# Reciprocal roots as a power on POOL, one activation table on ScalarE

**Profiler page.** The page is one execution under the profiler, slowest core; times in us unless marked ns, Lnnn a source line. Parts: engine busy times, 40 slices in busy tenths (PEclk is TensorE's granted clock), DMA queues, the critical chain, the costliest instruction groups (busy, mean ns, idle before and its releaser), DMA issues.

```text
span 147.4 us, 2274 instructions
## 1 busy us (share of the span) xinstructions
PE 108.9 (74%) x752; PEld 92.1 (63%) x752; DVE 113.3 (77%) x210; ACT 90.1 (61%) x180; POOL 108.3 (73%) x113
## 2 busy tenths in 40 slices
PE   0453995579996991999962599478999697399920
PEld 0343995247774991999851599235777596399910
DVE  0596279979999198569998549988999659658993
ACT  3010369999999876345552049998999894934400
POOL 4974968699999967648950763969999994838850
PEclk9999999999999998579999559969999999959985
DMA  5999003967000000000000000699300000000554
GB/s 124 352 357 382 6 0 72 212 145 149 0 0 7 0 0 0 0 0 0 4 0 0 0 0 0 147 144 211 73 0 4 2 0 0 0 4 0 213 198 157
DMA packets 20695, 10.93 MB, mean 74 GB/s; under 512 B 17323, under 2 KB 17579, under 8 KB 20684
## 3 DMA queue, kind: packets, MB, share of 16 engines
q1 hardware_dynamic: 20352, 10.49, 26.2%
q10 hardware_dynamic: 332, 0.30, 0.7%
HBM read 4.50 MB, written 2.10 MB: 45 GB/s over the span
## 4 chain that ended last, share of the span: by engine, by line
DVE 50%; PE 16%; issue 10%; ACT 10%; POOL 6%; DMA 4%; SPq 1%; POOLq 0%; DVEq 0%
DVE ab L640 20%; PE ps L405 7%; DVE ps L703 6%; DVE ss L621 5%; DVE bn L596 5%; DVE zn L630 4%; PE ps L429 4%; DMA xt<-in_xc 4%; POOL zt L330 3%; POOL zn L337 2%; ACT sig L522 2%; ACT hl L516 2%; PE ps L441 2%; DVE xa L710 2%; ACT L563 2%
## 5 line engine op out<-in xcount | busy, mean ns | idle before, releaser
L419 PE MATMUL ps<-w_pair,zt 128*128 128x320 f16 x256 | 37.9, 305 | 7.5 <-DMA zt<-hl 4.0
L419 PEld LDWEIGHTS ps<-w_pair,zt 128*128 128x128 f16 x256 | 24.6, 99 | 20.5 <-issue 11.2
L640 DVE TENSOR_TENSOR ab<-ps,sig 128x256 f32<-128x256 f32 x64 | 34.7, 608 | 2.1 <-ACT sig L522 2.0
L522 ACT ACTIVATE sig<-ps 128x384 f32<-128x384 f32 x64 | 30.8, 492 | 3.3 <-PE ps L419 0.8
L300 POOL TENSOR_TENSOR hl<-zn,hl 128x496 f16<-128x496 f32 x16 | 17.9, 1132 | 8.8 <-ACT hl L516 8.7
L405 PE MATMUL ps<-cst,y 128*128 128x128 f32 x128 | 20.4, 339 | 3.4 <-DVE y L616 3.4
L337 POOL TENSOR_TENSOR zn<-sig,zt 128x512 f32<-128x512 f32 x16 | 16.5, 1048 | 8.1 <-DVE zt L693 6.2
L405 PEld LDWEIGHTS ps<-cst,y 128*128 128x128 f32 x128 | 20.1, 253 | 3.5 <-issue 1.8
L317 POOL TENSOR_TENSOR xa<-xa,gb 128x512 f32<-128x512 f32 x16 | 21.1, 1319 | 1.3
L311 POOL TENSOR_TENSOR gb<-sig,b_out 128x512 f32<-128x512 f32 x16 | 20.4, 1275 | 0.0
L453 PE MATMUL ps<-w_out,zn 128*128 128x128 f32 x128 | 20.0, 307 | 0.4 <-ACT zn L546 0.2
(11 more groups left out here) (64 smaller groups left out, 140.8 us busy)
## 6 DMA issues: line engine op xcount, KB each, us to landing
xt<-in_xc SPq DMA_DIRECT2D x8, 256.0 KB, 5.3
xa<-in_x SPq DMA_DIRECT2D x8, 256.0 KB, 6.6
out<-xa SPq DMA_DIRECT2D x8, 256.0 KB, 2.0
zt<-hl SPq DMA_TRANSPOSE x16, 2.8
cst<-in_consts ACTq DMA_DIRECT2D x1, 131.0 KB, 4.4
raw<-in_weights ACTq DMA_DIRECT2D x1, 100.0 KB
cst<-in_consts ACTq DMA_DIRECT2D x1, 64.0 KB, 4.9
```

The source lines that it names most:

```text
L419: mm = nc.tensor.matmul(ps[:, pj_bank(g) + i, 0:2 * PROJ], zt[:, p // 2, :], w_pair[:, L, part].rearrange("r b w -> r (b w)"), start=(part ...
L522: nc.scalar.activation(sig[:, p[0]:p[-1] + 1, :].rearrange("q (n b) w -> q n b w", b=2), src[:, :, :, 0:GATES], ACT.Sigmoid).then_inc(s_si ...
L640: nc.vector.tensor_tensor(dst, src[:, :, :, GATES:PROJ], gate, ALU.mult).then_inc(s_ab, 1)
```

**Old kernel.**

| before | |
|---|---|
| median of 3 runs | 148.5 us |
| profiled execution, its time | 149.19 us |
| its span | 147.4 us |
| VectorE (DVE) busy | 113.3 us (77%) |
| TensorE (PE) busy | 108.9 us (74%) |
| GpSimd (POOL) busy | 108.3 us (73%) |
| ScalarE (ACT) busy | 90.1 us (61%) |
| mean granted TensorE clock | 0.915 |
| share of VectorE in the chain that ended last | 50% |
| five ACT_TABLE_LOADs, each | 1283 ns |

**Computes.**

```python
def triangle(z, ...):
    zn = layer_norm(z, ln_in_g, ln_in_b)            # over 32 channels, eps 1e-5
    a = sigmoid(zn @ W_ag + b_ag) * (zn @ W_ap + b_ap)
    b = sigmoid(zn @ W_bg + b_bg) * (zn @ W_bp + b_bp)
    g = sigmoid(zn @ W_g + b_g)
    tri = einsum('ikc,jkc->ijc', a, b)
    return g * (layer_norm(tri, ln_out_g, ln_out_b) @ W_z + b_z)

x = x + triangle(group_norm(x), *weights_0)         # group_norm: (x - mean) / sqrt(var + 1e-5), per channel
x = x + triangle(group_norm(x), *weights_1)
```

**Modification.** Every reciprocal root becomes one POOL instruction, `tensor_tensor` with `ALU.pow` and a tile of -0.5: one element per partition for the group norm, 16 for each LayerNorm step, and 16 and then 112 after the triangle (the 112 after the first gate scaling). ScalarE's roots, VectorE's reciprocals and the dummy activations that loaded the tables go. Epsilon enters the group norm by a second matmul that accumulates in PSUM, and the LayerNorm by a 33rd column of `sq` that holds it. The group norm is now a subtraction and a product, with three of its eight steps on VectorE instead of two. POOL's low part runs three steps behind its power, and the folded weights of the second layer are made at the end of the first.

```diff
-NORM_DVE = 2
+NORM_DVE = 3
 NORM_LAG = 2
-STD_LAG = 1
 HIGH_LAG, HIGH_FIRST = 3, 5
+LOW_LAG = 3
...
+        eps_row = sb("eps_row", [N, 4])
+        expo = sb("expo", [N, N])
...
-        sq = sb("sq", [N, 2, BANK])
+        sq = sb("sq", [N, 2, P1, C + 1])
...
+            nc.gpsimd.memset(eps_row[:, 0:2], 0.0).then_inc(s_eps, 1)
+            nc.gpsimd.memset(eps_row[:, 2:3], EPS).then_inc(s_eps, 1)
+            nc.gpsimd.memset(eps_row[:, 3:4], 0.0).then_inc(s_eps, 1)
+            nc.gpsimd.memset(expo[:, :], -0.5).then_inc(s_expo, 1)
+            nc.gpsimd.memset(sq[:, :, :, C:C + 1], EPS).then_inc(s_sq_eps, 1)
...
+            def gn_rstd(L):
+                if L == 0:
+                    pool.wait_ge(s_expo, 1)
+                pool.wait_ge(s_gvar, L + 1)
+                nc.gpsimd.tensor_tensor(gn_small[:, 2:3], gn_small[:, 1:2], expo[:, 0:1], ALU.pow).then_inc(s_gscale, 1)
+
             def group_norm(L, k):
                 if k == NORM_DVE:
-                    pool.wait_ge(s_gn, L + 1)
-                nc.gpsimd.tensor_scalar(y[:, step_cols(k)], xt[:, step_cols(k)], gn_small[:, 2:3], gn_small[:, 3:4],
-                                        ALU.mult, ALU.add).then_inc(s_y_pool, 1)
+                    pool.wait_ge(s_gscale, L + 1)
+                    pool.wait_ge(s_gmean, L + 1)
+                nc.gpsimd.tensor_scalar(y[:, step_cols(k)], xt[:, step_cols(k)], gn_small[:, 0:1], gn_small[:, 2:3],
+                                        ALU.subtract, ALU.mult).then_inc(s_y_pool, 1)
+
+            def token_rstd(L, k):
+                pool.wait_ge(s_ss, STEPS * L + k + 1)
+                nc.gpsimd.tensor_tensor(ss[:, 2, step_ps(k)], ss[:, 0, step_ps(k)], expo[:, 0:P1],
+                                        ALU.pow).then_inc(s_rstd, 1)
...
+            def tri_rstd(L, b):
+
+                if b.start == 0:
+                    pool.wait_ge(s_var, L + 1)
+                by_position = tot[:, 5, :].rearrange("j (b m) -> j m b", m=PG)
+                nc.gpsimd.tensor_tensor(by_position[:, :, b], tot[:, 3, :].rearrange("j (m b) -> j m b", m=PG)[:, :, b],
+                                        expo[:, :].rearrange("j (m b) -> j m b", m=PG)[:, :, b], ALU.pow
+                                        ).then_inc(s_trstd, 1)
...
+                gn_rstd(L)
                 for k in range(NORM_DVE, STEPS):
                     group_norm(L, k)
-                if L + 1 < LAYERS:
-                    folded(L + 1)
-                for k in range(STEPS):
-                    low_part(L, k)
+                for t in range(STEPS + LOW_LAG):
+                    if t < STEPS:
+                        token_rstd(L, t)
+                    if t >= LOW_LAG:
+                        low_part(L, t - LOW_LAG)
                 for k in range(STEPS):
                     gated_bias(L, k)
                 for e in range(PLAIN_DVE + 1, E_BANKS):
                     add_banks(L, e)
+                tri_rstd(L, slice(0, B * RSTD_FIRST))
                 for k in range(STEPS):
+                    if k == RSTD_FIRST:
+                        tri_rstd(L, slice(B * RSTD_FIRST, M))
                     gate_scale(L, k)
                     if k - RESULT_LAG in RESULT_POOL[L]:
                         residual(L, k - RESULT_LAG)
+                if L + 1 < LAYERS:
+                    folded(L + 1)
...
             def pool_moments(L):
+                if L == 0:
+                    pe.wait_ge(s_eps, 3)
+                else:
+                    pe.wait_ge(s_u, STEPS * L)
+                nc.tensor.matmul(ps[:, T_BANK, 0:4], pool_c, eps_row[:, :], start=True, stop=False)
                 pe.wait_ge(s_mv, L + 1)
-                nc.tensor.matmul(ps[:, T_BANK, 0:3], pool_c, mv[:, :], start=True, stop=True).then_inc(s_pool, 1)
+                pe.wait_ge(s_neg, L + 1)
+                nc.tensor.matmul(ps[:, T_BANK, 0:4], pool_c, mv[:, :], start=False, stop=True).then_inc(s_pool, 1)
...
-            def gn_std(L):
-                act.wait_ge(s_nmean, L + 1)
-                nc.scalar.activation(gn_small[:, 1:2], ps[:, T_BANK, 2:3], ACT.Sqrt, bias=gn_small[:, 0:1]).then_inc(s_gstd, 1)
+            def gn_negative(L):
+                act.wait_ge(s_aggr, L + 1)
+                nc.scalar.activation(mv[:, 3:4], mv[:, 0:1], ACT.Copy, scale=-1.0).then_inc(s_neg, 1)
 
             def square(L, k):
                 act.wait_ge(s_d, STEPS * L + k + 1)
                 if k >= 2:
                     act.wait_ge(s_ss, STEPS * L + k - 1)
-                nc.scalar.activation(sq[:, k % 2, :], ps[:, D_BANK + k % D_BUFS, :], ACT.Square).then_inc(s_sq, 1)
-
-            def token_std(L, k):
-                act.wait_ge(s_ss, STEPS * L + k + 1)
-                nc.scalar.activation(ss[:, 1, step_ps(k)], ss[:, 0, step_ps(k)], ACT.Sqrt, bias=eps[:, :],
-                                     scale=1.0 / C).then_inc(s_std, 1)
+                nc.scalar.activation(sq[:, k % 2, :, 0:C], ps[:, D_BANK + k % D_BUFS, :].rearrange("q (p c) -> q p c", c=C),
+                                     ACT.Square, scale=C**-0.5).then_inc(s_sq, 1)
...
-            def tri_std(L):
-                act.wait_ge(s_var, L + 1)
-                nc.scalar.activation(tot[:, 4, :], tot[:, 3, :], ACT.Sqrt, bias=eps[:, :], scale=1.0 / C**2).then_inc(s_tstd, 1)
...
-            nc.scalar.activation(scratch[:, 0:1], eps[:, :], ACT.Sqrt)
+            act.wait_ge(s_eps, 3)
+            nc.scalar.activation(gn_small[:, 3:4], eps_row[:, 2:3], ACT.Sigmoid)
...
-                gn_std(L)
-                for t in range(STEPS + STD_LAG):
-                    if t < STEPS:
-                        square(L, t)
-                    if 0 <= t - STD_LAG < STEPS:
-                        token_std(L, t - STD_LAG)
-                    if 0 <= t - HIGH_LAG < HIGH_FIRST:
+                gn_negative(L)
+                for t in range(STEPS):
+                    square(L, t)
+                    if t >= HIGH_LAG:
                         high_part(L, t - HIGH_LAG)
-
-                nc.scalar.activation(scratch[:, 2 * L + 1:2 * L + 2], eps[:, :], ACT.Sigmoid)
-                for k in range(min(HIGH_FIRST, STEPS + STD_LAG - HIGH_LAG), HIGH_FIRST):
-                    high_part(L, k)
...
-                nc.scalar.activation(scratch[:, 2 * L + 2:2 * L + 3], eps[:, :], ACT.Sqrt)
...
-                tri_std(L)
...
-                mean = ps[:, T_BANK, 0:1]
-                nc.vector.scalar_tensor_tensor(out=gn_small[:, 0:1], in0=mean, scalar=mean, in1=eps[:, :], op0=ALU.mult,
-                                               op1=ALU.subtract, reverse1=True).then_inc(s_nmean, 1)
-                dve.wait_ge(s_gstd, L + 1)
-                nc.vector.reciprocal(gn_small[:, 2:3], gn_small[:, 1:2]).then_inc(s_gscale, 1)
-                dve.wait_ge(s_gscale, L + 1)
-                nc.vector.tensor_scalar(gn_small[:, 3:4], mean, gn_small[:, 2:3], -1.0, ALU.mult, ALU.mult).then_inc(s_gn, 1)
+
+                nc.vector.tensor_scalar(gn_small[:, 1:2], ps[:, T_BANK, 0:1], ps[:, T_BANK, 3:4], ps[:, T_BANK, 2:3],
+                                        ALU.mult, ALU.add).then_inc(s_gvar, 1)
+                nc.vector.tensor_copy(gn_small[:, 0:1], ps[:, T_BANK, 0:1]).then_inc(s_gmean, 1)
 
             def group_norm(L, k):
                 if k == 0:
-                    dve.wait_ge(s_gn, L + 1)
-                nc.vector.tensor_scalar(y[:, step_cols(k)], xt[:, step_cols(k)], gn_small[:, 2:3], gn_small[:, 3:4],
-                                        ALU.mult, ALU.add).then_inc(s_y, 1)
+                    dve.wait_ge(s_gscale, L + 1)
+                    dve.wait_ge(s_gmean, L + 1)
+                nc.vector.tensor_scalar(y[:, step_cols(k)], xt[:, step_cols(k)], gn_small[:, 0:1], gn_small[:, 2:3],
+                                        ALU.subtract, ALU.mult).then_inc(s_y, 1)
 
             def sum_squares(L, k):
                 dve.wait_ge(s_sq, STEPS * L + k + 1)
-                nc.vector.tensor_reduce(ss[:, 0, step_ps(k)], sq[:, k % 2, :].rearrange("q (p c) -> q p c", c=C),
-                                        AX.X, ALU.add).then_inc(s_ss, 1)
-
-            def token_rstd(L, k):
-                dve.wait_ge(s_std, STEPS * L + k + 1)
-                nc.vector.reciprocal(ss[:, 2, step_ps(k)], ss[:, 1, step_ps(k)]).then_inc(s_rstd, 1)
+                if L == 0 and k == 0:
+                    dve.wait_ge(s_sq_eps, 1)
+                nc.vector.tensor_reduce(ss[:, 0, step_ps(k)], sq[:, k % 2, :, :], AX.X, ALU.add).then_inc(s_ss, 1)
...
-                nc.vector.tensor_tensor(tot[:, 2, :], tot[:, 0, :], tot[:, 0, :], ALU.mult).then_inc(s_mean2, 1)
+                nc.vector.scalar_tensor_tensor(out=tot[:, 2, :], in0=tot[:, 0, :], scalar=1.0 / C**2, in1=tot[:, 0, :],
+                                               op0=ALU.mult, op1=ALU.mult).then_inc(s_mean2, 1)
                 dve.wait_ge(s_mean2, L + 1)
 
```

(51 more changed lines are left out.)

**Predicted.** VectorE was taken to pace the normalization at 1.29 us a step; 2.7 us gained per layer, plus 0.4 after the triangle, less 1.4 for the long power, net 1.7, 3.4 in all: 145.0 us, range 139.5 to 152.0.

**Effect.** Run time went up by 59.5%.

| | before | after |
|---|---|---|
| median | 148.5 us | 237.0 us (4 runs, 236.22 to 238.06) |
| ratio to before | 1 | 1.595 (95% interval 1.582 to 1.608) |
| span of the profiled execution | 147.4 us | 234.8 us |
| POOL busy | 108.3 us (73%) | 208.4 us (89%) |
| mean granted TensorE clock | 0.915 | 0.749 |

A forecast was written before the change was run, and what follows sets the result against it.

The forecast's parts named there:

- the strongest way to the other side: Whole kernel: a power of 40 ns an element would give about 155 us; slower by over 2% had chance 0.27.
- the rival's size: About 155 us for the kernel if a power costs 40 ns an element; chance of over 2% slower 0.27.
- some six: POOL's power: estimated per element as some six plain operations of 2.5 ns, 14 ns, plus a fixed 0.1 us.
- the bad case: POOL's powers at 40 ns an element: 0.75 us per LayerNorm step, 4.6 us after the triangle; chance of slower 0.27.
- The 16-element power: POOL, ahead of the low part in each LayerNorm step: about 0.3 us, making POOL's period 1.43 us.
- the 112-element one: POOL, second part after the triangle, between first and second gate scaling: about 1.7 us, 1.4 us lost per layer.
- These two terms: POOL's power times: about 0.3 us for 16 elements, about 1.7 us for 112 after the triangle.
- goes wholly onto the end of each layer: After the triangle, at 40 ns an element: the 112-element power of 4.6 us fully lengthens each layer; chance of slower 0.27.
- makes POOL pace the normalization: LayerNorm, at 40 ns an element: a 0.75 us power lets POOL set the pace, eating the gain; chance of slower 0.27.
- Forecast gains for these: Per layer: 0.4 us at the group norm, 1.5 and 0.8 us from LayerNorm to gates, 0.4 us after the triangle.
- The middle one: LayerNorm to gates: last LayerNorm ends about 1.5 us sooner, ScalarE without the table load about 0.8 us more.
- a margin of 1.7 us a layer: Whole layer: predicted net gain of 1.7 us, from 2.7 and 0.4 us gained and 1.4 us lost.

**Why the prediction was wrong.**

The forecast was 145.0 us, faster by 2%, with 155 us as the strongest way to the other side. The kernel took 237.0 us. Direction, range and the rival's size all failed.

The main cause is the price of the power on POOL: 0.57 us for one element per partition, 2.90 us for 16 and 18.36 us for 112. With a product in place of the three powers, and nothing else moved, the kernel took 154.1 us, 83 us less.

**The step that failed: the price of a power, put at "some six" plain operations an element.** Nothing in the kernel before ran a power, and the forecast scaled one from a plain POOL operation (2.5 ns an element) to 14 ns, with 40 ns as the bad case. Measured: 161 ns, 64 plain operations. The 16-element power was put at 0.3 us and took 2.90; the 112-element one was put at 1.7 and took 18.36. These two terms were mis-sized by ten times; which instructions stand in series, and where, was planned rightly for them. The power after the triangle "goes wholly onto the end of each layer": with that one replaced by a product the kernel took 196.7 us, 40.4 less, of 42.6 us of instructions. That a costly power "makes POOL pace the normalization" held too: with a low part beside the power a step was 2.86 + 1.09 = 3.95 us, where VectorE had paced it at 1.29, and with the other powers also replaced the time fell by another 42.6 us. The smaller slips of the working change nothing: six times 2.5 ns is 15 and not 14, four low parts and not five stand ahead of the last power, and 148.5 less 3.4 is 145.1.

**The step that was missing: POOL's group norm was taken as unchanged.** The diff turned its pair product-sum into subtract-product; on POOL that takes 2.12 us in the mean for 512 elements instead of 0.83 us, five times in each layer, ahead of the first LayerNorm power in the queue. It is the subtraction: with five different pairs in the five steps, those with one took 2.07 to 2.23 us and the two without 0.76 and 1.03. Put back to product and sum, with all powers left, the kernel took 225.6 us (11.4 less); with cheap powers the same edit took it from 154.1 to 145.2 us (8.9 less).

**What was right: the gain without the power's price.** With products for the powers and the old pair in the group norm the kernel took 145.2 us, where the kernel before, timed along with it, took 149.1: 2.6% less. The traces of that kernel and of before give the parts:

| layer 0 | before | with both cheap |
|---|---|---|
| group norm, from the second moment (start) to the first y | 1.97 us | 1.61 us |
| first y to the first gate product | 16.8 us | 15.1 us |
| variance after the triangle (start) to the first output product | 2.55 us | 1.76 us |

Forecast gains for these were 0.4, 2.3 and 0.4 us; measured 0.36, 1.7 and 0.79. The middle one fell short. In the LayerNorm steps, taking the reciprocal's 0.16 us off VectorE gained only 0.07 us a step, as VectorE's sum over the channels took 0.69 to 0.70 us instead of 0.63. The added column is at most 0.02 us of that, because a sum of 32 columns that did not follow a reciprocal took 0.69 us already. Behind the steps, 1.1 us was gained where the table load of 1.28 us and its dummy of 0.20 had stood. The Trainium skill (ScalarE: Activation LUTs, Rules for kernel authors) budgets about 2.7 us for every switch to a different set. In layer 0 of the kernel before, the load is one instruction of 1.28 us that starts 0.02 us behind the root ahead of it, and the switch with its dummy is 1.5 us; the measurement decides. Taking it away is a real gain, but no match for powers of 23.2 us in the LayerNorm and 21.3 us after the triangle of the same layer.

**The sum of the loss.** From 145.2 to 237.0 us: 40.4 us powers after the triangle, 42.6 us the other powers, 8.9 us the subtraction. The shares hold for this order of putting them back; with all powers in place the subtraction is worth 11.4 us. The other powers' 42.6 us include what TensorE lost when it starved: its clock was 0.50 while POOL computed them and 0.58 in the first 8 us of layer 0's projections, where it had been 1.00. No run separates that. From the end of the last LayerNorm product to the end of the gate products was 20.1 us in layer 0 (52.7 to 72.8) and 18.5 us in layer 1 (165.1 to 183.7), against 18.4 us in both layers before (29.5 to 47.9 and 98.3 to 116.7); my estimate from these is about 2 us there for both layers together.

**What to carry to other kernels.**

An operation that no row has shown on its engine has no price yet: when it is to stand in series many times, bound it by where it would break the plan (here a margin of 1.7 us a layer over the 256 elements of the LayerNorm and triangle powers, some 7 ns an element above the 14 that were assumed, if all stand in series) and treat the plan as open until one has been timed. Moving a small instruction to an engine that is less busy counts elements times that engine's price, so 16 elements can outweigh 512. And read the operation pair of every instruction that a diff rewrites, not only of those it moves: `(x - m) * r` took 2.07 us on POOL, and both `x * r + b` and `(x + n) * r`, the pair that a negated mean would allow, 0.76.

**What the runs showed of the hardware that was not expected.**

- POOL's power on float32: 0.57, 2.90 and 18.36 us for 1, 16 and 112 elements per partition, 0.161 us for each further one between 16 and 112, the same for the exponents -0.5 and -1. A product takes 0.22 us for 16 and 0.44 for 112.
- A subtraction in POOL's TENSOR_SCALAR with two float32 scalars makes it 2.07 us for 512 elements, against 0.76 without one; as the first of POOL's five group norms each is about 0.27 us longer. POOL's TENSOR_TENSOR subtraction (the low part, float32 in and 16 bits out) shows nothing of it: 1.13 us for 496 elements. The Trainium skill (GPSIMD Engine Reference, section 3.1) puts a plain two-input operation at about 2.6 cycles an element. The plain rows here, 1.27 us for 512, or 2.5 ns an element, are of that order. The scalar subtraction takes 4.0 ns an element (2.07 us for 512), and the power 161 ns.
